# A recommender tower: twelve tables read whole instead of ten, both tiles interacted behind the fills

**Trace summary.** How to read it: one execution, slowest core, us unless ns; L and a number is a source line. 1 busy time by engine, 2 the same in 40 slices (tenths; PEclk the granted TensorE clock), 3 DMA queues, 4 the chain that set the end, 5 groups by cost and what they waited for, 6 DMA issues and landing times.

```text
span 90.0 us, 1548 instructions; the slowest of 8 cores (86.8 to 90.0 us)
## 1 busy us (share of the span) xinstructions
PE 62.2 (69%) x606; PEld 57.9 (64%) x606; DVE 45.6 (51%) x110; ACT 38.5 (43%) x85; POOL 45.0 (50%) x61
## 2 busy tenths in 40 slices
PE   0036089993780399669725996960999999499971
PEld 0023089982770399578615996951999999379960
DVE  1057999627930899969999000398000029900000
ACT  3109901584424042556280022399114429932231
POOL 0048799899989998999898986000000000000000
PEclk9999999999955558999997599997557999999999
DMA  1989999999999962111111212101000000000000
GB/s 21 188 209 297 292 311 341 326 320 314 322 324 308 303 234 64 31 33 29 55 33 29 58 29 66 29 0 16 14 4 0 0 7 0 12 11 0 7 0 0
DMA packets 2462, 10.43 MB, mean 116 GB/s; under 512 B 803, under 2 KB 1132, under 8 KB 1942
## 3 DMA queue, kind: packets, MB, share of 16 engines
q1 hardware_dynamic: 1374, 8.07, 29.8%
q0 software_dynamic: 1024, 2.10, 8.9%
q10 hardware_dynamic: 56, 0.15, 0.6%
HBM read 10.21 MB, written 0.00 MB: 114 GB/s over the span
## 4 chain that ended last, share of the span: by engine, by line
PE 38%; DVE 18%; POOL 15%; DMA 14%; issue 8%; ACT 3%; DVEq 0%
POOL emb L318 13%; DMA emb<-tbl,ids_ok 10%; DVE z L336 7%; PE hp L525 6%; PE hp L491 6%; DVE hot L441 6%; PE hp L493 5%; PE dots L512 5%; DMA ids_lim<-ids_cold 4%; PE dots L525 4%; DVE emb L328 3%; PE hp L535 2%; PE hp L523 2%; PE dots L523 2%; PE hp L528 1%
## 5 line engine op out<-in xcount | busy, mean ns | idle before, releaser
L318 POOL DMA_INDIRECT emb<-tbl,ids_ok x32 | 33.7, 1053 | 10.4 <-DVE ids_ok L427 5.1
L441 DVE TENSOR_SCALAR hot<-behind 128x512 fp32r<-128x512 f16 (+1 forms) x44 | 20.5, 537 | 1.4 <-ACT behind L347 1.4
L452 DVE TENSOR_TENSOR tab_lo<-raw,tab_hi 128x512 fp32r<-128x512 f32 (+1 forms) x20 | 14.7, 784 | 7.8 <-POOL tab_hi L312 4.0
L491 PE MATMUL hp<-hot,tab_hi 128*128 128x256 f32 x44 | 13.7, 338 | 3.7 <-issue 3.6
L491 PE MATMUL tp<-hot,tab_hi 128*128 128x256 f32 x42 | 13.7, 348 | 3.5 <-DVE tab_lo L452 3.3
L493 PE MATMUL tp<-hot,tab_lo 128*128 128x256 f32 x42 | 13.4, 341 | 0.0
L491 PEld LDWEIGHTS hp<-hot,tab_hi 128*128 128x128 f32 x44 | 10.6, 241 | 4.3 <-issue 4.3
L491 PEld LDWEIGHTS tp<-hot,tab_hi 128*128 128x128 f32 x42 | 10.5, 251 | 4.1 <-issue 4.1
L493 PE MATMUL hp<-hot,tab_lo 128*128 128x256 f32 x44 | 13.1, 325 | 0.0
L328 DVE COPY emb<-dots 10x160 f32<-10x160 f32 x8 | 2.5, 314 | 19.1 <-PE dots L512 19.0
L493 PEld LDWEIGHTS tp<-hot,tab_lo 128*128 128x128 f32 x42 | 10.6, 252 | 0.0
(11 more groups left out here) (50 smaller groups left out, 75.0 us busy)
## 6 DMA issues: line engine op xcount, KB each, us to landing
weights_sb<-weights SPq DMA_DIRECT2D x1, 2052.0 KB, 28.5
raw<-hot_tables SPq DMA_DIRECT2D x1, 1664.0 KB, 19.5
raw<-hot_tables SPq DMA_DIRECT2D x1, 1536.0 KB, 13.4
raw<-hot_tables SPq DMA_DIRECT2D x1, 1280.0 KB, 24.2
raw<-hot_tables SPq DMA_DIRECT2D x2, 512.0 KB, 7.2
emb<-tbl,ids_ok POOLq DMA_INDIRECT x32, 5.2
early_sb<-early SPq DMA_DIRECT2D x1, 192.0 KB, 7.6
hot_load_sb<-hot_load ACTq DMA_DIRECT2D x1, 147.3 KB
```

The costliest lines, as they stand in the source:

```text
L318: nc.gpsimd.indirect_dma_start(emb[s][:, n, :], None, cold_tables[n], bass.IndirectOffsetOnAxis(ids_ok[:, s, n:n + 1], 0),).then_inc(gathe ...
L441: last = nc.vector.tensor_scalar(hot[j % NPLACE][:, BLK * at:BLK * (at + len(ts))].rearrange("p (t b) -> p t b", b=BLK), behind[:, ts[0]:t ...
L452: last = nc.vector.tensor_tensor(tab_lo[t % NLOW][:, c, :], raw_of(t)[:, c, :], tab_hi[t % NSPLIT][:, c, :].bitcast(F32), ALU.subtract)
L491: nc.tensor.matmul(bank[:, 0:BLK], tab_hi[t % NSPLIT][:, c, :], hot_chunk(t, c), start=(c == 0), stop=False)
```

**Timings so far.**

| | before |
|---|---|
| time, median of 3 runs | 91.43 us |
| time of the profiled execution | 91.77 us |
| span of its slowest core (core 5; the cores span 86.8 to 90.0) | 90.0 us |
| busy: PE, DVE, ACT, POOL | 62.2, 45.6, 38.5, 45.0 us |
| instructions | 1548 |
| moved by DMA | 10.43 MB |
| mean granted TensorE clock of core 5 | 0.886 |

**Computes.**

```
e = stack([tbl_f[ids[:, f]] for f in 26 features], axis=1)       # (2048, 26, 128), float32
combined = concatenate([e, dense_x[:, None, :]], axis=1)         # (2048, 27, 128)
interact = einsum('bfd,bgd->bfg', combined, combined)
z = interact[:, triu_i, triu_j]                                  # the 351 pairs
h = concatenate([z, dense_x], axis=1)                            # (2048, 479)
h = maximum(h @ W_top1 + b_top1, 0)                              # W_top1 (479, 512)
h = maximum(h @ W_top2 + b_top2, 0)                              # W_top2 (512, 256)
y = h @ W_top3                                                   # W_top3 (256, 1)
```

**Patch.** Twelve tables are loaded whole and fourteen gathered (28 gathers of 128 rows instead of 32). The first three hot tables are not split: their float32 chunks are multiplied with the one-hot matrix directly. The nine others are split with `tab_hi` made by ScalarE alone, in five buffers instead of four, and `tab_lo` in four instead of three; `tab_lo` is signalled by halves. GpSimd sets the pads and the dense column in 24 smaller pieces, each waited for. Tile 1's dots get banks of their own, those of the fills; the two late fills lie between tile 0's two interaction parts and behind them, both tiles interact before any layer, and the layers use tile 0's banks. The relus are shared between ScalarE and VectorE. W1 is loaded apart from the other weights, over three tables once they are split; `z`, `h1`, `h2` lie over the three unsplit tables. The pairs of the first features reach `z` by four DMAs of a half tile each instead of two of a tile.

```diff
-NHOT = 10
+NHOT = 12
-ORDER = [NF] + COLD + HOT
+ORDER = [NF] + HOT + COLD
...
-HIGH_BY_POOL = {4: 12, 6: 16, 8: 20}
+NATIVE = [0, 1, 2]
+SPLIT = [3, 4, 5, 6, 7, 8, 9, 10, 11]
+NHIGH, NLOW = 5, 4
+AHEAD = 4
...
+EARLY = [("O", 0), ("O", 1), ("T", 0, 0), ("O", 2), ("O", 3), ("T", 0, 1), ("O", 4), ("O", 5), ("T", 0, 2),
+         ("O", 6), ("T", 0, 3), ("O", 7), ("O", 8), ("T", 1, 0), ("O", 9), ("T", 1, 1), ("O", 10), ("O", 11)]
 LATE = [("T", 1, 2), ("T", 1, 3)]
...
+        w1_sb = raw[:, CH0[W1_TABLES[0]]:CH0[W1_TABLES[-1] + 1], :].rearrange("p c e -> p (c e)").rearrange(
+            "p (k h) -> p k h", h=H1)
...
+        dots = [ctx.enter_context(nc.psum_tensor(f"dots{s}", [P, QUAD, SLOT], F32)) for s in range(NTILE)]
...
         def fill_bank(n):
-            return (tp + hp)[n % 4] if n < NEARLY else tp[n % 2]
+            return bank_of[1][n % NZBANK]
         def layer_bank(s, m):
-            return (hp[m % 2] if s == 0 else zp[m])[:, 0:P]
+            return bank_of[0][m][:, cols(s)]
...
+            sp.wait_ge(table_lo, 2 * (SPLIT.index(W1_TABLES[-1]) + 1))
+            sp.dma_start(w1_sb, d["w1"].rearrange("p (k h) -> p k h", h=H1)).then_inc(w1_in, 16)
+            for s in range(NTILE):
+                for part in range(NPART):
+                    sp.wait_ge(rest_by_vector[s], part + 1)
+                    sp.wait_ge(rest_by_scalar[s], part + 1)
+                    sp.dma_start(z[0:NREST * NREST, REST, part_cols(s, part)], rest[s][:, :, part_cols(0, part)]
+                                 ).then_inc(rest_in[s][part], 16)
...
 # ScalarE, behind the fills
-            for part in range(NPART):
-                place_dots(0, part)
             empty(NEARLY)
+            for s in range(NTILE):
+                for part in range(NPART):
+                    place_dots(s, part)
             act.wait_ge(weights_in, 16)
-            relu_first(0, 0)
-            relu_first(0, 1)
-            empty(NEARLY + 1)
-            relu_first(0, 2)
-            relu_first(0, 3)
-            for part in range(NPART):
-                place_dots(1, part)
...
 # VectorE, behind the fills
+            place_dots(0, 0)
+            last = len(FILLS) - 1
+            dve.wait_ge(filled, last + 1)
+            empty_features(nc.vector.tensor_copy, last, emptied_by_vector)
+            place_dots(0, 1)
+            for part in range(NPART):
+                place_dots(1, part)
...
 # TensorE, a fill of an unsplit table
+                    for c in range(NCH[t]):
+                        last = nc.tensor.matmul(bank[:, 0:BLK], raw_of(t)[:, c, :], hot_chunk(t, c).bitcast(F32),
+                                                start=(c == 0), stop=(c == NCH[t] - 1))
...
 # TensorE, behind the early fills
+            interact(0, 0)
             fill(NEARLY)
+            interact(0, 1)
             fill(NEARLY + 1)
...
+            for part in range(NPART):
+                interact(1, part)
+            pe.wait_ge(w1_in, 16)
+            for s in range(NTILE):
+                pe.wait_ge(dots_by_vector[s], NPART)
+                pe.wait_ge(dots_by_scalar[s], NPART)
+                for m in range(NH1):
+                    if s > 0:
+                        pe.wait_ge((h1_by_scalar, h1_by_vector)[m % 2][s - 1], m // 2 + 1)
+                    first_layer(s, m)
...
```

More of the change, by code:

```diff
@@ L29 @@
 NCOLD = len(COLD)
-ORDER = [NF] + COLD + HOT
+ORDER = [NF] + HOT + COLD
 PITCH = 32
 NCH = [-(-ROWS[f] // P) for f in HOT]
-CH0 = [sum(NCH[:t]) for t in range(NHOT + 1)]
-LOADS = [[0], [1], [2, 3, 4], [5, 6, 7], [8, 9]]
+LOADS = [[0], [1], [2, 3, 4], [5, 6, 7], [8, 9], [10, 11]]
 LOAD_OF = {t: n for n, ts in enumerate(LOADS) for t in ts}
+CH0 = [sum(NCH[:t]) for t in range(NHOT)]
+NCHUNK = sum(NCH)
+LAID = list(range(NHOT))
 PAIR = 2
@@ L46 @@
 assert NHOT % PAIR == 0
-NSPLIT = 4
-NLOW = 3
-HIGH_BY_POOL = {4: 12, 6: 16, 8: 20}
[L51 to L54, removed]
-NPLACE = 2
+NPLACE = 2
+NATIVE = [0, 1, 2]
+SPLIT = [3, 4, 5, 6, 7, 8, 9, 10, 11]
+assert sorted(NATIVE + SPLIT) == list(range(NHOT))
+NHIGH, NLOW = 5, 4
+AHEAD = 4
+SPLIT_CH = max(NCH[t] for t in SPLIT)
 PER_BANK = 4
-NGROUP = NCOLD // PER_BANK
-assert NCOLD % PER_BANK == 0
+NGROUP = -(-NCOLD // PER_BANK)
 QUAD = 32
@@ L84, in direct_feature, with pieces_until @@
 def direct_feature(j, k):
[L85 to L95, removed]
+    return FIRST_DIRECT + NQ * k + j
+PAD_SIZE, DENSE_SIZE = 16, 32
+PIECES = ([("pad", 0, b) for b in range(0, P, PAD_SIZE)] + [("dense", 0, b) for b in range(0, P, DENSE_SIZE)]
+          + [("pad", 1, b) for b in range(0, P, PAD_SIZE)] + [("dense", 1, b) for b in range(0, P, DENSE_SIZE)])
+FIRST_PIECE = 2
+def pieces_until(kind, s):
+    return sum(1 for k, tile, _ in PIECES if k == kind and tile <= s)
+EARLY = [("O", 0), ("O", 1), ("T", 0, 0), ("O", 2), ("O", 3), ("T", 0, 1), ("O", 4), ("O", 5), ("T", 0, 2),
+         ("O", 6), ("T", 0, 3), ("O", 7), ("O", 8), ("T", 1, 0), ("O", 9), ("T", 1, 1), ("O", 10), ("O", 11)]
 LATE = [("T", 1, 2), ("T", 1, 3)]
@@ L106, in members @@
 def members(g):
-    return range(PER_BANK * g, PER_BANK * (g + 1))
+    return range(PER_BANK * g, min(PER_BANK * (g + 1), NCOLD))
 def pair_tables(j):
@@ L137, with part_cols @@
 EARLY_PARTS, EARLY_WIDTH = laid_out(ident=P, dense_t=BLK)
-WEIGHT_PARTS, WEIGHT_WIDTH = laid_out(w1=NSTEP * H1 - H1, w2=NH1 * H2, w3=NH2, b1=NH1, b2=NH2, w1_dense=H1)
+WEIGHT_PARTS, WEIGHT_WIDTH = laid_out(w2=NH1 * H2, w3=NH2, b1=NH1, b2=NH2)
+W1_TABLES = [3, 4, 5]
+assert NSTEP * H1 == sum(NCH[t] for t in W1_TABLES) * P
 SPREAD_PARTS, SPREAD_WIDTH = laid_out(ids=BLK + 2, weights=NHOT * P // 2)
-def last_fill(s):
-    return max(n for n, f in enumerate(FILLS) if f[0] == "O" or f[1] == s) + 1
+def part_cols(s, part):
+    return slice(P * s + P // NPART * part, P * s + P // NPART * (part + 1))
 def build(nc, d, cold_tables, out):
@@ L170, in build @@
         embT = sb("embT", [P, BLK, PITCH])
-        raw = sb("raw", [P, CH0[NHOT], P])
-        tab_hi = [sb(f"tab_hi{k}", [P, SPLIT_CH, P], F32R) for k in range(NSPLIT)]
+        raw = sb("raw", [P, NCHUNK, P])
+        tab_hi = [sb(f"tab_hi{k}", [P, SPLIT_CH, P], F32R) for k in range(NHIGH)]
         tab_lo = [sb(f"tab_lo{k}", [P, SPLIT_CH, P], F32R) for k in range(NLOW)]
@@ L179, in build @@
         ident_sb, dense_t = (early_sb[:, EARLY_PARTS[name]] for name in ("ident", "dense_t"))
-        z = sb("z", [P, DENSE, BLK])
+        spare = raw[:, 0:CH0[len(NATIVE)], :].rearrange("p c e -> p (c e)")
+        SPARE_PARTS, spare_width = laid_out(h1=NH1 * BLK, z=DENSE * BLK, h2=NH2 * BLK)
+        assert spare_width <= CH0[len(NATIVE)] * P and NATIVE == LAID[0:len(NATIVE)]
+        h1, z, h2 = (spare[:, SPARE_PARTS[name]].rearrange("p (k b) -> p k b", b=BLK) for name in ("h1", "z", "h2"))
@@ L205, in second_bank, with dot_slots @@
         def second_bank(s, n):
-            return (tp, hp)[s][n][:, 0:P]
+            return bank_of[1][NH2 * s + n][:, 0:P]
         def out_bank(s):
-            return (tp, hp)[s][0][0:1, 0:P]
-        def dot_slots(i0, n):
-            return dots[:, i0:i0 + n, 0:2 * DOTS].rearrange("p i (e g) -> p i e g", g=DOTS)
+            return bank_of[0][s][0:1, NTILE * P:(NTILE + 1) * P]
+        def dot_slots(s, i0, n):
+            return dots[s][:, i0:i0 + n, 0:2 * DOTS].rearrange("p i (e g) -> p i e g", g=DOTS)
@@ L218, in build @@
         weights_in = sem("weights_in")
+        w1_in = sem("w1_in")
         tables_in = [sem(f"tables_in{n}") for n in range(len(LOADS))]
@@ L253, in raw_of, with high_of, low_of, wait_buffer @@
         def raw_of(t):
[L254 to L260, removed]
+            return raw[:, CH0[t]:CH0[t] + NCH[t], :]
+        def high_of(t):
+            return tab_hi[SPLIT.index(t) % NHIGH]
+        def low_of(t):
+            return tab_lo[SPLIT.index(t) % NLOW]
+        def wait_buffer(engine, t, buffers):
+            if SPLIT.index(t) >= buffers:
+                engine.wait_ge(filled, FILL_OF[SPLIT[SPLIT.index(t) - buffers]] + 1)
+        def empty_features(copy, n, done):
+            _, s, g = FILLS[n]
+            m = [1 + NHOT + k for k in members(g)]
+            copy(embT[:, cols(s), m[0]:m[-1] + 1].rearrange("d b f -> d f b"),
+                 fill_bank(n)[:, 0:P * len(m)].rearrange("d (f b) -> d f b", b=P)).then_inc(done, 1)
         block = ctx.enter_context(nc.Block())
@@ L266, in load_tables @@
             def load_tables(n):
-                chunks = slice(CH0[LOADS[n][0]], CH0[LOADS[n][-1] + 1])
+                chunks = slice(CH0[LOADS[n][0]], CH0[LOADS[n][-1]] + NCH[LOADS[n][-1]])
                 sp.dma_start(raw[:, chunks, :], d["hot_tables"][:, chunks, :]).then_inc(tables_in[n], 16)
@@ L303, in behind_gather @@
[L303 to L313, removed]
+                if not 0 <= i - FIRST_PIECE < len(PIECES):
+                    return
@@ new lines, in behind_gather @@
+                kind, s, b = PIECES[i - FIRST_PIECE]
+                done = sum(1 for k, _, _ in PIECES[:i - FIRST_PIECE + 1] if k == kind)
```

(150 more changed lines are left out.)

133 lines of the change are left out of this document (54 added, 79 removed).

**Effect.** The edit saved 13.0% of the run time.

The changed kernel takes 79.46 us (median of 4 runs, 78.88 to 79.71) against 91.36 us; the ratio is 0.870, with a 95% interval of 0.864 to 0.877. The profiled execution took 79.27 us at a span of 77.1 us (core 3; the cores span 75.2 to 77.1). In the runs with ten tables, and with ScalarE's rounding put into the kernel before (first alone, then with deeper buffers, then with pieces), the cores of one die were held up in most or all executions, so these are read from the four cores of the other die.

A forecast was written before the change was run, and what follows sets the result against it. The prediction took VectorE to bound the fills, with a tail after them: fills to 52 us plus a tail of 27.5 make a span of 79.5, plus 1.5 above the span gives 81 us, range 77.5 to 86 for 8 in 10.

The forecast's parts named there:

- The tail costs 27.5 us, 7 less: From tile 0's interaction to span's end: interaction and two fills 10 us, first layers 10.7, second layers 3.7, outputs, copy, store 3.1.
- The fills end at 52, 3.5 us earlier: Fills before tile 0's interaction: VectorE ends near 49 us and the last fill near 52, 3.5 earlier.
- 25.2 us of one-hots: VectorE's one-hots in the fills: 54 instructions instead of 44 make 25.2 us, against 20.5 before.
- Remainders: VectorE's remainders in the fills: 82 split chunks instead of 86 make 14.0 us, against 14.7 before.
- The unsplit tables cost TensorE 5 us, which fall where it was waiting: In the fills: unsplit tables cost TensorE some 5 us more, which fall where it was waiting.
- Without GpSimd's rounding 2 us of waits remain: VectorE's waits in the fills: 7.8 us before, half of them for GpSimd's rounding; 2 us left without it.
- VectorE bounds the fills: The fills hang on VectorE, which starts on them at about 8 us and ends near 49.
- GpSimd's gathers end near 50 and stay just off the path: GpSimd's 28 gathers (29.5 us) and 24 pieces end near 50 us and stay just off the path.
- The way to come out slower, the clock falling in the first layers: VectorE's waits return, fills end at 56; first-layer products take 1.71 instead of 0.89, 10 us more: 95 us; slower: 0.05.
- Time lies 1.5 us above the span: Whole kernel: the time was taken as the span of 79.5 us plus 1.5 us.

**Why the prediction was right, and where it was not.**

The main cause has two parts of nearly one size. **In the tail, both tiles interact before any layer**, so that TensorE works while dots are placed: 34.5 us became 28.6, and with that order alone undone the kernel took 89.66 us instead of 79.46. **In the fills, ScalarE rounds all split tables and has the buffers and lookahead to do so early**: they end at 48.5 instead of 55.5 us. With GpSimd's rounding back they ended at 64.6; with the shallower buffers and lookahead back at 50.8 to 52.1; and those two parts alone, added to the kernel before, brought the cores of one die to 48.4 to 49.5. The buffers are not the only way there: without them the changed kernel still kept more than half of the gain, and which of its other parts gave that was not separated. As a kernel that one was not faster (99.79 us), since the other die's cores were held up, which stays unexplained.

Of the 7.0 us of the fills, 4.7 come from VectorE, which ends its part at 45.0 instead of 49.7 us. The other 2.3 are TensorE's behind it: before, its last fills ran partly at half clock (0.77 in 48 to 55.5 us), after, the clock was 1.00.

The forecast was 81 us in a range of 77.5 to 86; measured were 79.46. Point by point:

- *The tail costs 27.5 us, 7 less.* Right in kind and size: 28.6. The interaction with its two fills took 11.0 us (forecast 10), the eight first-layer columns 10.9 (10.7), the second layers 3.6 (3.7).
- *The fills end at 52, 3.5 us earlier.* Right in direction, half in size: they end at 48.5, 7.0 earlier. The mis-sized term is VectorE's: 25.2 us of one-hots, scaled from the mean of 0.54 us, measured 19.5 at a mean of 0.43. The old mean mixed levels: the first eight took 2.9 us, 0.36 each start to start, the second eight 3.85, and the last ten 5.2. Remainders took 12.6 instead of 14.0, and VectorE started at 6.8 us instead of 8. VectorE's timeline in the kernel before, then after (start us, us, instructions, idle before):

```profile
7.21 2.89 DVE L441 TENSOR_SCALAR hot<-behind 128x512 fp32r<-128x512 f16 x8 [1.38 <-ACT behind L347]
12.53 3.85 DVE L441 TENSOR_SCALAR hot<-behind 128x512 fp32r<-128x512 f16 x8
...
41.51 5.25 DVE L441 TENSOR_SCALAR hot<-behind 128x512 fp32r<-128x512 f16 x10
46.68 3.02 DVE L452 TENSOR_TENSOR tab_lo<-raw,tab_hi 128x640 fp32r<-128x640 f32 x4
```

```profile
6.80 5.84 DVE L461 TENSOR_SCALAR hot<-behind 128x512 fp32r<-128x512 f16 x16 [1.38 <-ACT behind L382]
...
19.97 2.95 DVE L461 TENSOR_SCALAR hot<-behind 128x512 fp32r<-128x512 f16 x8 [3.20 <-PE dots L533]
...
41.94 3.04 DVE L471 TENSOR_TENSOR tab_lo<-raw,tab_hi 128x640 fp32r<-128x640 f32 x4
```

- *The unsplit tables cost TensorE 5 us, which fall where it was waiting.* Only in part: VectorE waited 3.2 us (the second line after) for their products before it could go on with one-hots, and the sum had nothing for that. The first of these tables took TensorE 6.6 us, the third 3.46.
- *Without GpSimd's rounding 2 us of waits remain.* VectorE's idle time at the remainders was 2.8 us, but the reason given was incomplete: moving the rounding alone left 9.4 us of waits on a core of the kernel before. The deeper buffers and lookahead, which the forecast did not price, are what made it true: with both undone in the changed kernel the waits were 10.6 us.
- *VectorE bounds the fills.* Not in the profile after: from 9.8 to 45.5 us the chain is TensorE's. Yet with all tables split, TensorE busy for 3.8 us less and VectorE's remainders 3.9 us longer, the kernel took 80.12 us, and VectorE was busy without a break from 16 to 32 us. VectorE ends at 45.0 and TensorE 2.9 us behind it. So the two are close; no run takes work from TensorE alone, and which of them bounds the fills stays open.
- *GpSimd's gathers end near 50 and stay just off the path.* Right: the last gather ran from 49.6 to 50.5 us, and tile 1's last fill at 54.5 did not wait. The room is small: with ten tables, four gathers more, the four undisturbed cores spanned 3.8 us more.
- *The way to come out slower, the clock falling in the first layers,* did not happen: the granted clock was 1.00 there, against 0.66 before. It did with the old order, at 0.77 and 0.64. The clock is a part of the tail's gain, and its size is not settled: products whose result nobody reads, put into TensorE's wait in the kernel before, brought the first layer to full clock but delayed it by 1.2 us, and gave 1.0 us, ratio 0.990 (0.978 to 1.002). The two columns that ran at half clock before took 5.5 us and would take 2.7, so an estimate is up to 2.8 of the 5.9 us.
- *Time lies 1.5 us above the span.* 2.2 in the profiled execution.

Left open in part: why VectorE's one-hots became faster (0.54 to 0.43 us). The runs tie it to what GpSimd does beside them. With ScalarE's rounding put into the kernel before, the fourth group, ten one-hots, took 3.27 us on core 4 instead of 4.98 beside GpSimd's rounding. But the second eight took 3.85 us in both, ahead of GpSimd's first rounding (at 24.5 us) and beside its memsets of 128x160; with the memsets in waited-for pieces of 128x80 they took 2.96. And with GpSimd's rounding given back to the changed kernel, ten one-hots beside it took only 3.87 and 4.09 us, the mean of all 0.446. The Trainium skill, SBUF — State Buffer, section "SBUF: two separate sides", says that VectorE and GpSimd share a port pair, which, where VectorE's instruction is of a kind that needs it, one instruction holds whole. The slower one-hots agree with it in kind, but no run shows it as the cause.

**What to carry to other kernels.**

Where an engine waits for another to finish one tile, look for the same stage of the next tile: it fills the wait with needed work and keeps the clock up, at the price of separate banks. When work is moved off a late engine, price the buffers that the new owner needs to run ahead: in the kernel before, on undisturbed cores, the move without them brought the fills 0.8 us forward, and with them 6.5. And look at the single groups before you scale a mean: here it mixed one-hots of 0.36 us with ones of over 0.5.

**What the runs showed of the hardware.**

The first table's fill ran at half speed although the row of the granted clock says 1.00 for 8 to 16 us (first line; PE, PEld, DVE, ACT, POOL busy us, then the clock, DMA share, GB/s). Weight loads of its stretch (9.8 to 15 us), then of the third table's (20.3 to 23.3), in busy us and mean ns:

```profile
8.00:16.00 8.00, 6.46 (x17) 4.93 (x16) 5.16 (x14) 2.26 (x4) 6.64 (x11) 1.00 0.99 303
L533 PEld LDWEIGHTS dots<-hot,raw 128*128 128x128 f32 x13 | 4.2, 329 | 3.1 <-DVE hot L461 2.0
```

```profile
L533 PEld LDWEIGHTS dots<-hot,raw 128*128 128x128 f32 x15 | 2.9, 190 | 0.4
```

Eight chunks took 6.6 us (9.81 to 16.4) and later 3.46: the levels of 1.2 and 2.4 GHz. TensorE had waited 1.5 us ahead of it and had been busy for 2.4 of the first 8 us. The Trainium skill, TensorE: Matmul & The Clock Gate, Part 1, says that half rate is the default and activity lifts it, and that recorded clock events are not always to be trusted; this trace agrees with both: weight loads of 329 ns became 190 with TensorE at work without a break, and the row read 1.00 over both.

Cores of one die stood still in kernels whose gathers followed each other, for a stretch at least, with nothing between them: on a held-up core of the kernel before with ScalarE's rounding, gathers were issued 1.21 us apart and ScalarE waited 13.2 us for nothing that its own core's records show. The changed kernel has them mostly 1.4 to 1.8 us apart and shows no such standstill. Whether the distance is the reason stays open; with GpSimd's pieces put between them, that kernel with deeper buffers took 92.9 instead of 99.79 us, and two cores still ended their fills at 56.0 and 56.6.
